# Score, mask and maxima products of an attention kernel on 64-row tiles, with a closer pace of maxima

## The chip, the cores and the metric

One Trainium2 chip, all 8 cores, each with its own part of the work and no exchange between them. The metric is the time in microseconds (us) of the slowest core on the device. One core has TensorE (PE, with PEld for its weight loads), VectorE (DVE), ScalarE (ACT), GpSimd (POOL) and SyncE (SP), which issues most transfers.

## The reference

x has shape (2, 2048, 256). Three layers follow one another, each added to x:

```python
x = x + 0.5 * ffn(layernorm(x))     # 8 experts of 256 x 256; an expert counts where its gate is over 0.5
x = x + attention(layernorm(x))     # 16 heads of 16, causal; queries and keys pass through gelu and partly rope
x = x + 0.5 * ffn(layernorm(x))
scores = einsum('bhqd,bhkd->bhqk', q, k) / 4;  attn = softmax(causal scores);  out = attn @ v
```

## The kernel before, in words

Four cores share one of the two batches. Each has all 2048 keys (16 tiles of 128) and 512 queries of its own, 32 out of each key tile's rows, so the causal work is the same on every core. The first layer runs on gathered rows, in two units of 128; a branch (`more_than_fast`) with further units is entered only if more rows than that are chosen. Then the blocks of keys, values and queries are made, and the attention runs in 4 head groups of 4 heads; the last layer follows on the core's own 512 queries.

Two heads make a pair. `ks` and `qs` hold a pair's operands on 128 partitions: head 0 of the pair on partitions 0 to 63, head 1 on 64 to 127. On each half 48 rows carry the split parts of one head, two more carry the negated row maximum (high and low part) against rows of ones, and the rest is zero. `qs` has two versions of each query block (index x): in the one the lower half is zero, in the other the upper, so that a product over all 128 rows gives the scores of one head.

A softmax row needs its maximum ahead of the scores. The maxima of group g + 1 run between the scores of group g:

- A maxima product (`maxima`, line 1083) multiplies 128 queries by 512 keys of one head into one of three PSUM banks (4, 5, 7) in turn. VectorE reads the bank to one number a row (line 1476; line 1479 where the causal mask is added), and the bank is free again. A group has 40, 16 of them masked.
- After a group's 40 comes `m_fold`: VectorE folds the maxima (line 1533) and rounds them (1536), GpSimd takes the low part (786). Then `m_turn`: TensorE turns them (1204), VectorE copies them (`mrow`, 1542), and SyncE stores them into the spare rows of `qs` (613). The group's first scores wait for that store (1210).
- Scores (line 1217): for a unit of one or two key tiles and one pair, one product for each key tile and head, head 0 into bank 2p and head 1 into bank 2p + 1, heads alternating; then one mask product for each head (1220). ScalarE takes the exponential of both banks at once (902). The next scores of that pair wait for it.
- Values (line 1233): for each key tile and head 17 columns of weights (16 of values, one of ones) into 17 partitions of bank 6, the four heads at partitions 0, 32, 64 and 96, so each on column tiles of its own. They come two units behind the scores.

Groups 0 to 2 take 9 units (key tile 0; pairs (1, 15) to (7, 9); key tile 8), so that all but two have 512 columns for a head; group 3 takes 16 units of one tile (512, 480, ... 32 columns), so that its output tiles end early. Beside group 3 and after it the steps `t_turn` to `t_mask` finish the attention of each query tile (turn, projection, normalise, logits, gate) and the last layer's products (1301) follow.

The order on TensorE is written out ahead by `attention_steps`, a planner with a clock for each engine. `take` emits a maximum: 0.22 us on the clock of TensorE and, as the pace, 0.6 on VectorE's. `fill(cost)` adds the cost of a score or value step to TensorE's clock and emits maxima as long as VectorE's clock is less than 0.8 ahead. A score step costs `unit.width * 2 / 2400 + 0.1`, a value step `unit.width * 2 / 1200 + 0.05`. All engines follow this one order.

Of the kernel before, what the change touches and what calls it, by code (L numbers as in the profile page):

```python
# [23 lines left out]
P = 128  # L24
# [6 lines left out]
BLK = TPB * P  # L31
NBLK = NT // TPB
SHARE = CORES // B
OWN = P // SHARE
OWN_BLK = TPB * OWN
Q = NT * OWN
# [8 lines left out]
HALF = P // 2  # L45
# [6 lines left out]
CHUNKS = NE // 2  # L52
RING_OWN = 4
LAG = 2
BY = 6
SHARED = (4, 5, 7)
K_BANKS = ((4, 5), (2, 3))
# [45 lines left out]
def attention_steps():  # L103
# [14 lines left out]
    last = max_steps(0, [QT - 2])[PLACED[QT - 1][2]:] + max_steps(0, [QT - 1])  # L118
    start = len(last) - 4 * NBLK
# [7 lines left out]
    clock = {"pe": 0.0, "dve": 0.0, "act": 0.0}  # L127
# [4 lines left out]
    def take():  # L132
        step = later.pop(0)
        order.append(step)
        if step[0] == "m_fold":
            clock["dve"] += 0.6
            turns.append((clock["dve"] + 1.5, ("m_turn", step[1])))
        else:
            clock["pe"] += 0.22
            clock["dve"] = max(clock["dve"], clock["pe"]) + 0.6  # L140

    def stage():

# [85 lines left out]
    slot, filled, used = 0, {}, {}  # L229
# [39 lines left out]
def build_program(nc, shapes):  # L269
# [9 lines left out]
    with ExitStack() as ctx:  # L279
# [7 lines left out]
        psum = ctx.enter_context(nc.psum_tensor("psum", [P, 8, BLK], F32))  # L287
# [3 lines left out]
        mask_left = sb("mask_left", [P, P], BF16)  # L291
        mask_right = sb("mask_right", [P, OWN], BF16)
# [52 lines left out]
        mask_q = sb("mask_q", [P, BLK])  # L345
# [105 lines left out]
        fs = semaphores("fs", EXPERTS)  # L451
# [23 lines left out]
        c_slot = sem("c_slot")  # L475
# [21 lines left out]
        Y = NE + 2  # L497
# [14 lines left out]
        def first_columns(bank, unit):  # L512


            if len(unit.tiles) == 1:
                return bank[:, 0:OWN].unsqueeze(1)
            second = unit.tiles[1][1]
            return bank.rearrange("p (s c) -> p s c", c=OWN)[:, 0:second // OWN + 1:second // OWN, :]
# [7 lines left out]
        def kpair(g, p):  # L526
            return ks[g // 2][:, g % 2 * PAIRS + p, :]

        def qpair(g, p):
            return qs[g // 2][:, g % 2 * PAIRS + p, :, :]  # L530
# [424 lines left out]
        def _(pe):  # L955
# [67 lines left out]
            def chosen_units(f, units):  # L1023
                def turn(u):
                    pe.wait_ge(f[f"gathered{u % 2}"], 16 * (u // 2 + 1))
                    after(pe, f["y"], Y * (u - 1))
                    for k in range(KT):
                        last = pe.transpose(psum[:, 6 + u % 2, k * P:(k + 1) * P], gxn[:, u % 2, k * P:(k + 1) * P], ident[:, :])
                    last.then_inc(f["turned"], 1)

                experts_tensor(f, units, turn, lambda u, x, k: (xh_a, xl_a)[x][:, u % 2, k, :], lambda u: (f["low"], u + 1))
# [26 lines left out]
            chosen_units(ff, len(FAST_UNITS))  # L1058
            with pe.If(more_than_fast(pe)):
                chosen_units(fs, len(MORE_UNITS))  # L1060

            pe.wait_ge(s_w, 16 * WEIGHTS)

# [10 lines left out]
            def maxima(e):  # L1074
                _, g, h, a, c, slot = e
                if g == 0:
                    pe.wait_ge(bs["stacked"], 2 * a + 2)
                    pe.wait_ge(bs["query"], 2 * a + 2)
                elif g == G // 2:
                    pe.wait_ge(bs["stacked"], 2 * STACKS + 4)  # L1080
                    pe.wait_ge(s_zero, 4)
                bank_free(slot.before)
                pe.matmul(psum[:, slot.bank, :], qpair(g, h // 2)[:, h % 2, a * P:(a + 1) * P],  # L1083
                          kpair(g, h // 2)[:, c * BLK:(c + 1) * BLK], start=True, stop=True).then_inc(c_slot, 1)

            def bank_free(reader):

# [88 lines left out]
            for e in STEPS:  # L1176
# [22 lines left out]
                elif e[0] == "m_turn":  # L1199
                    _, g, slot = e  # L1200
# [6 lines left out]
                elif e[0] == "scores":  # L1207
# [6 lines left out]
                    after(pe, c_exp, count_scores(g, i, p) - 2)  # L1214
                    for j, at in unit.tiles:
                        for x in range(2):
                            pe.matmul(psum[:, 2 * p + x, at:at + Q - OWN * j], kpair(g, p)[:, j * P:(j + 1) * P],  # L1217
                                      qpair(g, p)[:, x, OWN * j:Q], start=(at == 0), stop=False, skip_group_check=True)
                    for x in range(2):
                        last = pe.matmul(first_columns(psum[:, 2 * p + x, :], unit), mask_left[:, :],  # L1220
                                         mask_right[:, :].unsqueeze(1).to_broadcast([P, len(unit.tiles), OWN]),
                                         start=False, stop=True, skip_group_check=True)
                    last.then_inc(c_scores, 1)
                elif e[0] == "pv":
# [387 lines left out]
def masks(j, place):  # L1612

    import numpy as np
    query = (np.arange(P) // OWN) * P + OWN * j + np.arange(P) % OWN
    key = (np.arange(BLK) // P) * P + place[np.arange(BLK) % P]
    mask_q = np.where(key[None, :] <= query[:, None], np.float32(0), np.float32(MASKED))  # L1620
    left, right = np.zeros((HALF, P), np.float32), np.zeros((HALF, OWN), np.float32)
    left[np.arange(OWN), np.arange(OWN)] = 1
    left[OWN] = place > OWN * j + OWN - 1
    right[:OWN] = np.where(np.arange(OWN)[:, None] > np.arange(OWN)[None, :], np.float32(MASKED), np.float32(0))
    right[OWN] = MASKED
    return mask_q, np.concatenate([left, 0 * left]), np.concatenate([right, 0 * right])


# [57 lines left out]
```

## Time and profile before

| | |
|---|---|
| median of 3 runs | 311.3 us (311.18 to 313.75) |
| profiled execution | 310.95 us |
| its span on the slowest core (first to last instruction) | 309.5 us; all cores 305.8 to 309.5 |
| busy, share of the span | PE 88%, PEld 56%, DVE 62%, ACT 46%, POOL 21% |
| share of the chain that ended last | PE 76%, DVE 10%, DMA 4%, POOL 4%, issue 4%, ACT 2% |
| maxima products, line 1083 | 160, 62.5 us busy |
| score products, line 1217 | 256, 53.2 us busy |
| mask products, line 1220 | 172 records, 19.4 us busy |
| value products, line 1233 | 512 records, 38.5 us busy |
| readings of maxima, lines 1476 and 1479 | 160, 62.2 + 42.2 us busy |

The profile is of one execution, on its slowest core (core 3). Busy times of PE are of matmuls that overlap one another: the distance from start to start is the better measure. A row of the timeline merges neighbours of one kind (x4: four of them); in brackets stands the idle time ahead of the first and what ended it.

### The profile page before, as it was taken

To read this page: it belongs to the slowest core of one execution; us is meant where nothing else is said; L and a number is where in the kernel's file an instruction comes from. 1 tells how busy PE (TensorE), PEld (TensorE's weight loads), DVE (VectorE), ACT (ScalarE), POOL (GpSimd) and SP (SyncE) were. 2 spreads that over 40 slices of the span, in tenths; PEclk is the share of its full clock that TensorE was granted. 3 is DMA by queue.
4 is the path that set the end of the run, shared out by engine and by line. 5 is a ranking of instruction groups with operands and counts; after the bars stand their busy time and mean duration, and the time that the engine had idled before them with its cause. 6 is when DMAs were issued, how large, how long until landed. Compare 5 with 4: busy or idle time off the path is not lost.

```text
span 309.5 us, 4795 instructions; the slowest of 8 cores (305.8 to 309.5 us)
## 1 busy us (share of the span) xinstructions
PE 273.4 (88%) x1721; PEld 172.6 (56%) x1721; DVE 192.5 (62%) x498; ACT 143.6 (46%) x213; POOL 64.4 (21%) x96
## 2 busy tenths in 40 slices
PE   4789189648999988989999999999997999989995
PEld 1333137414676765664666567656774446765673
DVE  2570876700457977898888888878881002336774
ACT  0055400004777846876755465545555677511200
POOL 9730050330437646700002100000000000001000
PEclk9979769958999999997999999999999899989998
DMA  5999731126010100003100000000000000000000
GB/s 150 311 284 205 173 123 34 37 71 207 0 70 8 61 0 2 0 0 82 42 0 3 4 0 0 2 5 0 2 0 4 0 2 1 2 0 3 17 27 24
DMA packets 13211, 15.14 MB, mean 49 GB/s; under 512 B 1926, under 2 KB 10638, under 8 KB 13168
## 3 DMA queue, kind: packets, MB, share of 16 engines
q1 hardware_dynamic: 12800, 14.00, 16.9%
q0 software_dynamic: 384, 0.80, 0.9%
q8 instruction: 15, 0.25, 0.3%
q14 instruction: 12, 0.10, 0.1%
HBM read 11.70 MB, written 3.80 MB: 50 GB/s over the span
## 4 chain that ended last, share of the span: by engine, by line
PE 76%; DVE 10%; DMA 4%; POOL 4%; issue 4%; ACT 2%; SPq 0%; POOLq 0%; DVEq 0%
PE psum L1083 13%; PE psum L1217 13%; PE psum L1233 11%; PE psum L1301 8%; PE psum L1002 4%; PE psum L987 3%; PE psum L1139 2%; PE psum L1125 2%; PE psum L1159 2%; PE psum L1093 2%; PE psum L1094 2%; PE psum L959 2%; DMA qs<-mrow 2%; PE psum L1220 2%; DMA gxn<-xn_d,idx 1%
## 5 line engine op out<-in xcount | busy, mean ns | idle before, releaser
L902 ACT ACTIVATE prob<-psum 128x1024 f32<-128x1024 f32 (+15 forms) x86 | 69.3, 846 | 52.7 <-PE psum L1220 52.5
L1476 DVE TENSOR_REDUCE pmax<-psum 128x1 f32<-128x512 f32 x96 | 62.2, 685 | 8.0 <-PE psum L1083 6.5
L1083 PE MATMUL psum<-ks,qs 128*128 128x512 f32 x160 | 62.5, 452 | 2.8 <-DVE pmax L1476 1.1
L1217 PE MATMUL psum<-qs,ks 128*128 128x32 f32 (+15 forms) x256 | 53.2, 321 | 2.1 <-DMA qs<-mrow 2.0
L1217 PEld LDWEIGHTS psum<-qs,ks 128*128 128x128 f32 x256 | 44.6, 193 | 12.8 <-ACT prob L902 5.5
L1479 DVE CUSTOM_DVE_ANT_0 unread_max<-psum,mask_q 128x512 f32<-128x512 f32 x64 | 42.2, 687 | 6.8 <-PE psum L1083 6.4
L1233 PE MATMUL psum<-prob,vg 128*17 128x512 f32 (+15 forms) x512 | 38.5, 405 | 0.0
L1083 PEld LDWEIGHTS psum<-ks,qs 128*128 128x128 f32 x160 | 27.4, 191 | 14.3 <-issue 7.1
L959 PE MATMUL psum<-before,ones_b 128*128 128x512 bf16 x50 | 19.6, 578 | 11.0 <-DMA xn_d<-xn,idx 6.4
L1301 PE MATMUL psum<-wet_r,ks 128*128 128x512 f32 x96 | 26.4, 423 | 0.0
L786 POOL TENSOR_TENSOR mhl<-nmax,mhl 128x16 f32<-128x16 f32 x4 | 0.9, 221 | 97.9 <-DVE mhl L1536 97.9
L1301 PEld LDWEIGHTS psum<-wet_r,ks 128*128 128x128 f32 x96 | 18.1, 197 | 4.7 <-issue 0.9
L1233 PEld LDWEIGHTS psum<-prob,vg 128*17 128x17 f32 x512 | 10.9, 98 | 17.5 <-issue 10.5
L1220 PE MATMUL psum<-mask_right,mask_left 128*128 128x32 bf16 (+1 forms) x172 | 19.4, 192 | 0.0
L959 PEld LDWEIGHTS psum<-before,ones_b 128*128 128x128 bf16 x50 | 6.5, 135 | 22.3 <-issue 16.7
L1503 DVE TENSOR_TENSOR vg<-psum,bv_s 128x256 f32<-128x256 f32 x16 | 6.0, 419 | 16.2 <-PE psum L1139 16.2
L1220 PEld LDWEIGHTS psum<-mask_right,mask_left 128*128 128x128 bf16 x172 | 10.1, 100 | 5.9 <-issue 4.6
L683 POOL TENSOR_TENSOR rstd<-mean_var,eps_s 128x4 f32<-128x4 f32 (+1 forms) x8 | 1.8, 226 | 50.0 <-DVE mean_var L1572 46.9
L755 POOL TENSOR_TENSOR qs<-gel_q,qs 16x512 fp32r<-16x512 f32 x8 | 10.3, 1282 | 5.8 <-ACT qs L891 5.2
L1002 PE MATMUL psum<-wet_r,xh_a 128*128 128x512 f32 x32 | 10.5, 408 | 0.2 <-DVE xl_a L1385 0.2
L1326 DVE BATCH_NORM_STATS2 stats<-xs 128x6 f32<-128x256 f32 x16 | 5.6, 414 | 7.3 <-POOL sel L662 4.6
L1366 DVE SCALAR_TENSOR_TENSOR x_own<-psum,half_mask,x_own 128x256 f32<-128x256 f32 x16 | 7.7, 482 | 3.2 <-PE psum L1301 3.2
(200 smaller groups left out, 392.5 us busy)
## 6 DMA issues: line engine op xcount, KB each, us to landing
xs<-x_dram SPq DMA_DIRECT2D x4, 512.0 KB, 7.5
wet_s<-wet_dram SPq DMA_DIRECT2D x4, 512.0 KB, 10.9
xn_d<-xs SPq DMA_DIRECT2D x4, 512.0 KB, 7.5
xs<-xn_d SPq DMA_DIRECT2D x4, 512.0 KB, 6.6
cos_s<-cos_t_dram SPq DMA_DIRECT2D x4, 256.0 KB
sin_s<-sin_t_dram SPq DMA_DIRECT2D x4, 256.0 KB
x_d<-x_dram SPq DMA_DIRECT2D x1, 512.0 KB, 11.1
x_own<-x_d SPq DMA_DIRECT2D x4, 128.0 KB, 4.2
```

Of the source, the lines that this page charges most:

```text
L755: pool.tensor_tensor(query, gel_q[rows, :, :], query.bitcast(F32), ALU.subtract).then_inc(bs["query"], 1)
L902: act.activation(prob[:, prob_slot(g, i), 2 * p:2 * p + 2, 0:unit.width], psum[:, 2 * p:2 * p + 2, 0:unit.width], ACT.Exp, scale=SCALE).th ...
L959: pe.matmul(psum[:, 7, :], ones_b[:, :], before[:, :].unsqueeze(1).to_broadcast([P, TPB, P]), start=True, stop=True)
L987: last = pe.matmul(psum[0:NE, 4 + n % 2, :], wrt_s[:, k, :], xnT_of(n)[:, k, :], start=(k == 0), stop=(k == KT - 1))
L1002: last = pe.matmul(psum[:, q % RING, :], x_of(u, x, k), wet_r[:, w, k, c * BLK:(c + 1) * BLK], start=(n == 0), stop=(n == 3 * KT - 1))
L1083: pe.matmul(psum[:, slot.bank, :], qpair(g, h // 2)[:, h % 2, a * P:(a + 1) * P], kpair(g, h // 2)[:, c * BLK:(c + 1) * BLK], start=True, ...
L1217: pe.matmul(psum[:, 2 * p + x, at:at + Q - OWN * j], kpair(g, p)[:, j * P:(j + 1) * P], qpair(g, p)[:, x, OWN * j:Q], start=(at == 0), sto ...
L1220: last = pe.matmul(first_columns(psum[:, 2 * p + x, :], unit), mask_left[:, :], mask_right[:, :].unsqueeze(1).to_broadcast([P, len(unit.ti ...
L1233: last = pe.matmul(psum[h * VW:h * VW + VC, 6, OWN * j:Q], vg[:, j, g * HG + h, :], prob[:, prob_slot(g, i), h, at:at + Q - OWN * j], star ...
L1301: last = pe.matmul(psum[:, q % RING_OWN, :], (xh_e, xl_e)[x][:, k, a * P:(a + 1) * P], wet_r[:, w, k, c * BLK:(c + 1) * BLK], start=(n == ...
L1476: dve.reduce_max(best, psum[:, slot.bank, :], AX_X).then_inc(c_read, 1)
L1479: dve.tensor_tensor_reduce(out=unread_max[:, slot.n % 2, :], in0=psum[:, slot.bank, :], in1=mask_q[:, :], scale=1.0, scalar=LOWEST, op0=AL ...
```

## The change

- The scores and masks of groups 1 to 3 take only the 64 rows of their head, as weights and as moving rows: head 0 on rows 0 to 63, head 1 on rows 64 to 127. So do the maxima products of groups 2 and 3 (`g - 1 in ROW_GROUPS`), which run between the scores of groups 1 and 2. Scores of group 0 and maxima of groups 0 and 1 keep 128 rows.
- The mask tables hold their 64 rows twice, where the second half was zero. For group 0's masks, on 128 rows, the masked value is added twice.
- The planner's pace of maxima is 0.56 instead of 0.6.
- In the branch for further units TensorE waits at its end for their sums.

```diff
@@ -52,6 +52,7 @@
 CHUNKS = NE // 2
 RING_OWN = 4
 LAG = 2
+ROW_GROUPS = (1, 2, 3)
 BY = 6
 SHARED = (4, 5, 7)
 K_BANKS = ((4, 5), (2, 3))
@@ -137,7 +138,7 @@
             turns.append((clock["dve"] + 1.5, ("m_turn", step[1])))
         else:
             clock["pe"] += 0.22
-            clock["dve"] = max(clock["dve"], clock["pe"]) + 0.6
+            clock["dve"] = max(clock["dve"], clock["pe"]) + 0.56
 
     def stage():
 
@@ -1058,6 +1059,7 @@
             chosen_units(ff, len(FAST_UNITS))
             with pe.If(more_than_fast(pe)):
                 chosen_units(fs, len(MORE_UNITS))
+                pe.wait_ge(fs["y"], Y * len(MORE_UNITS))
 
             pe.wait_ge(s_w, 16 * WEIGHTS)
 
@@ -1080,8 +1082,9 @@
                     pe.wait_ge(bs["stacked"], 2 * STACKS + 4)
                     pe.wait_ge(s_zero, 4)
                 bank_free(slot.before)
-                pe.matmul(psum[:, slot.bank, :], qpair(g, h // 2)[:, h % 2, a * P:(a + 1) * P],
-                          kpair(g, h // 2)[:, c * BLK:(c + 1) * BLK], start=True, stop=True).then_inc(c_slot, 1)
+                rows = slice(HALF * (h % 2), HALF * (h % 2 + 1)) if g - 1 in ROW_GROUPS else slice(0, P)
+                pe.matmul(psum[:, slot.bank, :], qpair(g, h // 2)[rows, h % 2, a * P:(a + 1) * P],
+                          kpair(g, h // 2)[rows, c * BLK:(c + 1) * BLK], start=True, stop=True).then_inc(c_slot, 1)
 
             def bank_free(reader):
 
@@ -1214,11 +1217,13 @@
                     after(pe, c_exp, count_scores(g, i, p) - 2)
                     for j, at in unit.tiles:
                         for x in range(2):
-                            pe.matmul(psum[:, 2 * p + x, at:at + Q - OWN * j], kpair(g, p)[:, j * P:(j + 1) * P],
-                                      qpair(g, p)[:, x, OWN * j:Q], start=(at == 0), stop=False, skip_group_check=True)
+                            rows = slice(HALF * x, HALF * (x + 1)) if g in ROW_GROUPS else slice(0, P)
+                            pe.matmul(psum[:, 2 * p + x, at:at + Q - OWN * j], kpair(g, p)[rows, j * P:(j + 1) * P],
+                                      qpair(g, p)[rows, x, OWN * j:Q], start=(at == 0), stop=False, skip_group_check=True)
                     for x in range(2):
-                        last = pe.matmul(first_columns(psum[:, 2 * p + x, :], unit), mask_left[:, :],
-                                         mask_right[:, :].unsqueeze(1).to_broadcast([P, len(unit.tiles), OWN]),
+                        rows = slice(HALF * x, HALF * (x + 1)) if g in ROW_GROUPS else slice(0, P)
+                        last = pe.matmul(first_columns(psum[:, 2 * p + x, :], unit), mask_left[rows, :],
+                                         mask_right[rows, :].unsqueeze(1).to_broadcast([rows.stop - rows.start, len(unit.tiles), OWN]),
                                          start=False, stop=True, skip_group_check=True)
                     last.then_inc(c_scores, 1)
                 elif e[0] == "pv":
@@ -1623,7 +1628,7 @@
     left[OWN] = place > OWN * j + OWN - 1
     right[:OWN] = np.where(np.arange(OWN)[:, None] > np.arange(OWN)[None, :], np.float32(MASKED), np.float32(0))
     right[OWN] = MASKED
-    return mask_q, np.concatenate([left, 0 * left]), np.concatenate([right, 0 * right])
+    return mask_q, np.concatenate([left, left]), np.concatenate([right, right])
 
 
 def kernel(L0_attn_x, L0_attn_wq, L0_attn_bq, L0_attn_wqc, L0_attn_bqc, L0_attn_wqr, L0_attn_bqr, L0_attn_wkv,
```

## Rows read from the trace of the kernel before

**Rows 1.** Busy time by stage: stretch, its length, engines' busy time (instructions), clock, DMA

```profile
143.50:174.40 30.90, 30.76 (x247) 20.77 (x246) 25.96 (x61) 16.67 (x18) 2.99 (x5) 0.94 0.14 32
174.40:206.70 32.30, 32.16 (x277) 21.21 (x277) 27.36 (x65) 17.35 (x20) 0.22 (x1) 1.00 0.01 2
206.70:231.10 24.40, 24.40 (x206) 16.10 (x207) 20.85 (x44) 13.52 (x15) 0.00 (x0) 1.00 0.00 1
...
238.30:270.30 32.00, 31.57 (x307) 18.36 (x307) 5.92 (x23) 21.59 (x43) 1.50 (x4) 0.94 0.01 1
```

**Rows 2.** Who waited for whom, 174.4 to 206.7 us: total, times, longest

```profile
DVE unread_max L1479 <- PE psum L1083: 2.7, 6, 0.7
...
DVE pmax L1476 <- PE psum L1083: 1.8, 6, 0.4
```

**Rows 3.** Chain that ended last, 230 to 240 us: start, length, what

```profile
235.05 0.69 DVE mrow L1542
...
235.76 0.60 SPq L613
...
236.40 1.86 DMA qs<-mrow
```

**Rows 4.** Timeline of TensorE at the start of group 3

```profile
238.30 0.73 PE L1217 MATMUL psum<-qs,ks 128*128 128x512 f32 x2 [1.81 <-DMA qs<-mrow]
```

**Rows 5.** TensorE by stretches of 2 us: length, busy (instructions), clock, DMA

```profile
238.00:240.00 2.00, 1.70 (x16) 0.79 0.00 0
240.00:242.00 2.00, 2.00 (x17) 0.50 0.00 0
242.00:244.00 2.00, 2.00 (x18) 0.86 0.00 0
```

**Rows 6.** Line 825, the cast of the first layer's gathered rows

```profile
L825 ACT CAST xh_a<-psum x2: 373/373/373, 45.5 to 46.3; 128x256 fp32r<-128x256 f32 x2
```

**Rows 7.** Timeline of TensorE, one unit of group 1: start, length, line

```profile
186.46 1.06 PE L1233 MATMUL psum<-prob,vg 128*17 128x480 f32 x16
187.44 0.73 PE L1083 MATMUL psum<-ks,qs 128*128 128x512 f32 x2
188.01 0.70 PE L1217 MATMUL psum<-qs,ks 128*128 128x416 f32 x4
188.55 0.23 PE L1220 MATMUL psum<-mask_right,mask_left 128*128 128x64 bf16 x2
188.62 0.48 PE L1083 MATMUL psum<-ks,qs 128*128 128x512 f32 x1
```

**Rows 8.** The same, the second maxima product alone

```profile
187.78 0.39 PE L1083 MATMUL psum<-ks,qs 128*128 128x512 f32 x1
```

**Rows 9.** Timeline of TensorE, the narrowest scores of group 3

```profile
268.82 0.38 PE L1217 MATMUL psum<-qs,ks 128*128 128x32 f32 x2
269.05 0.21 PE L1220 MATMUL psum<-mask_right,mask_left 128*128 128x32 bf16 x2
```

**Rows 10.** Timeline of TensorE, all that runs at 190.16 to 190.20

```profile
189.84 0.40 PE L1083 MATMUL psum<-ks,qs 128*128 128x512 f32 x1
190.16 0.57 PE L1233 MATMUL psum<-prob,vg 128*17 128x448 f32 x4
```

**Rows 11.** Timeline of VectorE in groups 1 and 2

```profile
187.98 1.89 DVE L1476 TENSOR_REDUCE pmax<-psum 128x1 f32<-128x512 f32 x3 [0.34 <-PE psum L1083]
190.04 1.29 DVE L1476 TENSOR_REDUCE pmax<-psum 128x1 f32<-128x512 f32 x2 [0.17 <-PE psum L1083]
...
203.43 0.67 DVE L1542 CAST mrow<-psum 8x512 fp32r<-8x512 f32 x1
204.03 1.26 DVE L1476 TENSOR_REDUCE pmax<-psum 128x1 f32<-128x512 f32 x2
```

**Rows 12.** Timeline of ScalarE, exponentials in groups 2 and 3

```profile
228.44 1.94 ACT L902 ACTIVATE prob<-psum 128x1024 f32<-128x1024 f32 x2 [1.75 <-PE psum L1220]
...
246.88 1.67 ACT L902 ACTIVATE prob<-psum 128x896 f32<-128x896 f32 x2 [0.70 <-PE psum L1220]
```

## The prediction

> **What bounds the kernel now.** I read the busy time by stage first, then who waited for whom in one stage, then the chain of work that ended last, then single products. The stages [rows 1]: between 143.5 and 238.3 us the scores and softmax of head groups 0 to 2 run, with the maxima of the next group laid between them; from 238.3 to 270.3 us group 3 runs without maxima. The reader is to see that TensorE is busy for all of these stretches but a per cent, VectorE for 85% of the second and third, ScalarE for little more than half. That VectorE does not set the pace shows in the waits of the second stretch [rows 2]: it stands 4.5 us there, always for a maxima product. So TensorE bounds, with VectorE some 15% behind it. At the seam to group 3 another chain ends last [rows 3]: the copy of the folded maxima (0.69), SyncE's queue (0.60) and the store into the queries (1.86), for which TensorE stands 1.81 us [rows 4]. After that stand the granted clock is at the lower of its two levels (1.2 instead of 2.4 GHz) for a while [rows 5]: 0.79, 0.50 and 0.86 over three stretches of 2 us, a loss of 0.42 + 1.0 + 0.28 = 1.7 us.
>
> **Parts that cost nothing.** The added wait on the second unit list's sums lies in a branch that runs only with more than two units of chosen rows; two casts of gathered rows were made, so two units ran [rows 6], and the branch isn't entered. The mask tables change on the host, with the same bytes. Group 0's scores and group 1's maxima keep 128 rows.
>
> **Scores and masks on 64 rows.** One product of 512 columns takes 0.23 us from start to start in a row of full products: 187.78 to 188.01 [rows 7, 8], so 0.45 ns a column. Four score products (416, 416, 96, 96) take 0.54 us to the masks, the two masks 0.07 [rows 7]; for 1024 columns that is 0.46 of streaming, the rest weight loads. Where nothing hides a load it shows alone: two products of 32 columns take 0.23 us [rows 9], 0.115 each, hardly any of it streaming. On 64-row tiles the two heads of a pair have weights, rows and PSUM banks of their own, and they stand next to each other in the order. Nothing in this trace runs row tiles, so the gain is bound from both sides. Nearest row: the four heads of a value product sit on four column tiles; four products of 448 columns start within 0.04 us and all end 0.57 us after the first start [rows 10], so there tiles run wholly side by side. Other end: one after the other as now, gain 0. Below that: the same plus changes of tile shape. These cost, by the rows, 0.09 on the way in (maximum to value product 0.32 instead of 0.23, [rows 10]) and 0.11 on the way out (0.34 instead of 0.23, [rows 7, 8]), 0.2 a round. I take side by side, as the column tiles show it.
> Then a pair costs once the wider product: for units of two key tiles (480+32, 448+64, ... 288+224) it saves 0.45 ns times 2688 columns = 1.21, and one load of 0.115 in each of seven units, 0.8; the units of 512 and 256 save 0.23 and 0.115. Sum 2.33 for one pair, 4.65 for a group. Groups 1 and 2: 9.3 us. Group 3 (16 single tiles; from 256 columns up the columns, below that a load): (3456 x 0.45 ns + 7 x 0.115) x 2 = 4.7 us. The masks' 0.07 halves: 36 x 0.03 = 1.0 in groups 1 and 2, 32 x 0.03 = 1.0 in group 3.
> A price that only a page has: the Trainium skill (TensorE: Matmul & The Clock Gate, Part 3) gives 3.07 for four row tiles instead of 4; an estimate by that share would take about a quarter off these gains, 1 us in group 3 and nothing where VectorE bounds.
>
> **Maxima and order.** By the planner's own costs a unit of two key tiles has 1.96 us of scores and values, and each maximum adds 0.22 to TensorE's clock and the pace to VectorE's; n x 0.6 = 1.96 + 0.22 n gives 5.1 maxima a unit, with 0.56 it gives 5.8. Followed to the end, the last maximum of group 3 stands behind the second scores of unit 4 of group 2, not behind the values of that unit with unit 6's scores begun. Until group 1's maxima are done (about 166 us) the same products lie in the same stretch: 0. By the start of group 1's scores 11 maxima of group 2 are placed, not 9, so that start moves from 174.4 to 174.9.
>
> **From there to group 3's scores.** TensorE needed 63.9 us, 1.8 of it standing. Less scores and masks: 62.1 - 9.3 - 1.0 = 51.8, and less still where two maxima run side by side (0 to 69 x 0.115 = 7.9). Now VectorE. 69 maxima, back to back 0.605 each (three in 1.89, two in 1.29, where each record reaches 0.08 into the next) [rows 11]: 41.7. One copy of the folded maxima takes 0.6 (203.43 to 204.03) [rows 11]; the one fold and two turns of the output are put at the same, 2.4 for the four: 44.1. But each value product keeps TensorE from the three maxima banks for 0.98 us, and VectorE stands 0.34 and 0.17 in a unit now [rows 11]. With a faster TensorE I keep 0.3 for each of the 14 value products in this stretch (bounds 0 and 0.5): 4.2, so the last maximum is read 48.3 us in (44.1 to 51.1). TensorE, some 1.3 us ahead of that read, then has 4 value products (0.98, with change of shape 1.1), 8 scores (six 0.4, two 0.3) and the turn of the maxima (0.4): 7.8, less 1.3 = 6.5. ScalarE has seven exponentials in it, six of 1024 columns at 0.97 and one of 512 at some 0.55, 6.4 us [rows 12], and keeps up just so. The store's chain after the turn is 0.69 + 0.60 + 1.86 = 3.2 us [rows 3]; behind that turn TensorE has some 4 us of work, so the stand of 1.8 us is hidden, and the lower clock after it goes too. Group 3 starts at 174.9 + 48.3 + 6.5 = 229.7 instead of 238.3: 8.6 us gained. VectorE bounds this stretch then, and that is why the 10 to 18 us that TensorE saves in it don't all arrive. The waits of maxima products for a bank hold up what is queued behind them on TensorE, scores and values; two units of lag cover that.
>
> **Group 3 and the end.** Saved: 4.7 of scores, 1.0 of masks, 1.7 of lower clock. Taken back: ScalarE needs 1.67 us for two exponentials of 896 columns and stood 0.70 before them [rows 12]; two scores at 0.4 and a value product at 0.9 make 1.7 on TensorE now, so in the first six units ScalarE takes over and keeps 1.0. Eleven steps on full tiles (turns, projection, logits) now lie among 64-row scores: 11 x 0.2 = 2.2 at most, less where a value product lies next to them anyway; I take 1.2 (0 to 2.2). The Trainium skill (TensorEngine Tiling, Tiling Modes) says that a change of tiling mode, not of tile, drains TensorE; by that rule the whole 2.2 falls due, 1.0 more and 298.5, and the change into and out of value products in the rows agrees with it. Net 7.4 - 2.2 = 5.2. The last 39 us keep their products.
> Sum: 8.6 + 5.2 = 13.8 off the profiled execution's 310.95 us (span 309.5), 297.2; that execution lies 0.35 below the median of the runs, so 297.5.
>
> **Rivals.** (1) The 64-row tiles run one after another. Then only the order changes: the last maxima come earlier, the store is hidden (1.8) and the lower clock after it (1.7); changes of shape give some back: 308. For it: products on one engine otherwise run in order, and no row shows row tiles. Against: the column tiles. (2) VectorE's gaps behind value products close, since both maxima after one run side by side: 4.2 more, and 293. For it: three banks. Against: 0.605 x 3 is 1.8 us, and a bank that comes free as a value product begins is filled again 0.98 + 0.11 us and the new product's own 0.5 later [rows 7]. (3) Slower: the granted clock. TensorE stands more often now, and it went to the lower level after its stand at 236.5 [rows 4, 5]. One such stretch costs 1.7 us of TensorE's work; between 167 and 257 us eight of them eat the whole gain, with eleven it would be 316. Against it: the third stretch stands at a clock of 1.00 with VectorE close behind, and a slower TensorE is a busier one, which ends the stretch.
>
> **How the numbers follow.** Forecast 0.70; rival 1 0.13; rival 2 0.10; rival 3 0.07, of which 0.05 is slower by over 1%. A measurement of this kernel tells about 1% (3 us) from no change. The forecast's own terms (gaps 44.1 to 51.1, changes of shape, ScalarE) span 293 to 302; the range reaches from rival 2 to near rival 1: 292 to 306. Faster by over 1% means under 308.2: the forecast, rival 2 and half of rival 1, 0.87; the same 0.08; slower 0.05.
>
> **What would show it.** Right: in group 2's scores two products of a pair start within hundredths of a microsecond; VectorE is busy for some 92% of the stretch from 175 to 223 us; the copy of group 3's fold near 226 instead of 235; no wait for the store into the queries before group 3; the first combined expert product near 257 instead of 270.3; ScalarE's standing in group 3 halved. Wrong: score products of a pair a full stream apart (rival 1); a granted clock below 0.9 anywhere between 175 and 240 (rival 3); TensorE still busy for all of group 1's stretch, which would make it the bound and its changes of shape dearer than taken here.

## The result, and the profile after

The changed kernel takes 301.6 us (median of 4 runs, 300.5 to 302.75), the kernel before 311.6 beside it (311.18 to 313.75): a ratio of 0.967 with a 95% interval of 0.961 to 0.972. The forecast was 297.5 with a range of 292 to 306: the sign and the range held, the size was 4 us too large. The profiled execution took 300.5 us, with a span of 299.0 on the slowest core (core 0) and 296.0 to 299.0 over all cores. One execution is left out of what follows: of two with the order by head and half the reading, one took 307.55 us, with the four cores of one die at a clock of 0.86 to 0.87 and the others at 0.95 to 0.96.

Score products are now line 1221, masks 1225, values 1238, maxima 1086, their readings 1481 and 1484. The chain that ended last, by engine:

```profile
PE 71%; DVE 13%; issue 5%; POOL 4%; ACT 3%; DMA 2%; POOLq 0%; DVEq 0%; ACTq 0%
```

It has 5 points less TensorE, 3 more VectorE and 2 less DMA than before. The busy time by stretch (length; busy time of TensorE, its weight loads, VectorE, ScalarE and GpSimd; clock; DMA), to be held against [rows 1], says it more sharply. The first stretch lies within group 1's scores (176.8 to 207.5 us), the second holds their end and most of group 2's, the third is group 3; below the dots stand 175 to 223 us.

```profile
180.00:202.40 22.40, 21.00 (x198) 11.75 (x198) 21.25 (x53) 13.58 (x14) 0.22 (x1) 1.00 0.01 2
202.40:228.90 26.50, 25.61 (x264) 13.58 (x260) 22.89 (x55) 16.71 (x18) 0.22 (x1) 1.00 0.01 2
233.00:261.20 28.20, 27.11 (x311) 14.11 (x309) 5.91 (x23) 21.57 (x44) 1.50 (x4) 1.00 0.01 1
...
175.00:223.00 48.00, 45.58 (x427) 24.50 (x421) 44.52 (x105) 27.37 (x31) 0.22 (x1) 1.00 0.01 2
```

VectorE is busy for 95% of the first stretch where it was 85%, and TensorE stands where it did not: VectorE has become the bound there, as the runs with half the reading confirm below. The clock is full in all of these stretches. TensorE's timeline of one unit, against [rows 7]:

```profile
191.95 1.06 PE L1238 MATMUL psum<-prob,vg 128*17 128x448 f32 x16
192.94 0.50 PE L1086 MATMUL psum<-ks,qs 64*128 64x512 f32 x2
193.28 0.40 PE L1221 MATMUL psum<-qs,ks 64*128 64x384 f32 x4
193.52 0.20 PE L1225 MATMUL psum<-mask_right,mask_left 64*128 64x64 bf16 x2
193.56 0.48 PE L1086 MATMUL psum<-ks,qs 64*128 64x512 f32 x1
194.31 0.46 PE L1086 MATMUL psum<-ks,qs 64*128 64x512 f32 x1 [0.28 <-DVE pmax L1481]
194.32 0.62 PE L1221 MATMUL psum<-qs,ks 64*128 64x352 f32 x3
```

Two maxima products take 0.34 us to the scores (192.94 to 193.28), as long as the first one alone took before (0.34 with the change of shape, [rows 7, 8]); four scores take 0.24 to the masks (before 0.54), two masks 0.04 (before 0.07). In the records of the trace the two maxima start 4 ns apart (192.942 and 192.946), the wide scores 2 ns, the narrow ones 3 ns. So the tiles run wholly side by side; if a product on 64 rows were merely quicker, the second would start behind the first. The last two rows are new: a maxima product waits for VectorE to free its bank, and the scores behind it wait too.

VectorE's timeline, against [rows 11], and the seam to group 3, against [rows 3, 4] (VectorE, then SyncE's queue and TensorE):

```profile
193.47 3.08 DVE L1481 TENSOR_REDUCE pmax<-psum 128x1 f32<-128x512 f32 x5 [0.24 <-PE psum L1086]
...
225.74 0.69 DVE L1484 CUSTOM_DVE_ANT_0 unread_max<-psum,mask_q 128x512 f32<-128x512 f32 x1
226.35 0.08 DVE L1484 DVE_READ_ACCUMULATOR2_ANT pmax<- 128x1 f32 x1
...
228.92 0.68 DVE L1547 CAST mrow<-psum 8x512 fp32r<-8x512 f32 x1 [1.86 <-PE psum L1207]
```

```profile
229.62 1.25 SPq L614 DMA_DIRECT2D qs<-mrow  x2
...
232.99 0.47 PE L1221 MATMUL psum<-qs,ks 64*128 64x512 f32 x2
```

VectorE keeps gaps behind value products, 0.24 in this row; from group 1's first scores to the last reading there are ten of 0.19 to 0.27 and one of 0.59. Group 3's first scores (232.99) follow the masks before them with no wait for the store.

### The profile page after: what moved, and what is told of

Read it like the earlier page. It is cut to its first block, busy times and chain, and to the rows that moved or that the text cites. A ratio compares the mean times of both kernels' runs of the same rounds, so it can differ in the third digit from the quotient of the medians.

```text
span 299.0 us, 4795 instructions; the slowest of 8 cores (296.0 to 299.0 us)
## 1 busy us (share of the span) xinstructions
PE 258.6 (86%) x1721; PEld 156.0 (52%) x1721; DVE 190.5 (64%) x498; ACT 144.2 (48%) x213; POOL 64.4 (22%) x96
## 4 chain that ended last, share of the span: by engine, by line
PE 71%; DVE 13%; issue 5%; POOL 4%; ACT 3%; DMA 2%; POOLq 0%; DVEq 0%; ACTq 0%
PE psum L1086 12%; PE psum L1238 10%; PE psum L1221 8%; PE psum L1306 7%; PE psum L1003 4%; PE psum L988 3%; DVE pmax L1481 3%; PE psum L1142 2%; PE psum L1128 2%; PE psum L1162 2%; PE psum L1096 2%; PE psum L1097 2%; PE psum L960 2%; DVE unread_max L1484 2%; DMA gxn<-xn_d,idx 2%
## 5 line engine op out<-in xcount | busy, mean ns | idle before, releaser
L903 ACT ACTIVATE prob<-psum 128x1024 f32<-128x1024 f32 (+15 forms) x86 | 70.5, 846 | 41.3 <-PE psum L1225 40.3
L1086 PE MATMUL psum<-ks,qs 128*128 128x512 f32 (+1 forms) x160 | 61.5, 469 | 5.0 <-DVE pmax L1481 2.1
L1481 DVE TENSOR_REDUCE pmax<-psum 128x1 f32<-128x512 f32 x96 | 61.1, 684 | 6.3 <-PE psum L1086 5.9
L1221 PE MATMUL psum<-qs,ks 64*128 64x32 f32 (+24 forms) x256 | 43.4, 331 | 0.9 <-ACT prob L903 0.8
L1086 PEld LDWEIGHTS psum<-ks,qs 128*128 128x128 f32 (+1 forms) x160 | 26.6, 189 | 21.0 <-issue 8.9
L1221 PEld LDWEIGHTS psum<-qs,ks 64*128 64x128 f32 (+1 forms) x256 | 30.6, 188 | 13.0 <-ACT prob L903 6.6
L960 PE MATMUL psum<-before,ones_b 128*128 128x512 bf16 x50 | 17.3, 522 | 11.0 <-DMA xn_d<-xn,idx 6.4
L1306 PE MATMUL psum<-wet_r,ks 128*128 128x512 f32 x96 | 25.2, 407 | 0.0
L1225 PE MATMUL psum<-mask_right,mask_left 64*128 64x32 bf16 (+3 forms) x172 | 20.6, 194 | 0.0
L787 POOL TENSOR_TENSOR mhl<-nmax,mhl 128x16 f32<-128x16 f32 x4 | 0.9, 223 | 90.6 <-DVE mhl L1541 90.6
L1225 PEld LDWEIGHTS psum<-mask_right,mask_left 64*128 64x128 bf16 (+1 forms) x172 | 10.2, 95 | 5.4 <-issue 2.1
L756 POOL TENSOR_TENSOR qs<-gel_q,qs 16x512 fp32r<-16x512 f32 x8 | 10.2, 1280 | 5.8 <-ACT qs L892 5.2
L1003 PE MATMUL psum<-wet_r,xh_a 128*128 128x512 f32 x32 | 10.5, 408 | 0.4 <-DVE xl_a L1390 0.4
```

The source lines that it names most:

```text
L756: pool.tensor_tensor(query, gel_q[rows, :, :], query.bitcast(F32), ALU.subtract).then_inc(bs["query"], 1)
L903: act.activation(prob[:, prob_slot(g, i), 2 * p:2 * p + 2, 0:unit.width], psum[:, 2 * p:2 * p + 2, 0:unit.width], ACT.Exp, scale=SCALE).th ...
L960: pe.matmul(psum[:, 7, :], ones_b[:, :], before[:, :].unsqueeze(1).to_broadcast([P, TPB, P]), start=True, stop=True)
L1003: last = pe.matmul(psum[:, q % RING, :], x_of(u, x, k), wet_r[:, w, k, c * BLK:(c + 1) * BLK], start=(n == 0), stop=(n == 3 * KT - 1))
L1086: pe.matmul(psum[:, slot.bank, :], qpair(g, h // 2)[rows, h % 2, a * P:(a + 1) * P], kpair(g, h // 2)[rows, c * BLK:(c + 1) * BLK], start= ...
L1306: last = pe.matmul(psum[:, q % RING_OWN, :], (xh_e, xl_e)[x][:, k, a * P:(a + 1) * P], wet_r[:, w, k, c * BLK:(c + 1) * BLK], start=(n == ...
```

## Where the time went

Each core's timeline has four marks: the copy of group 0's folded maxima (the first of four `mrow` copies; some expectations below call it the folding of group 1's maxima), the first scores of group 1, the first scores of group 3, the first combined expert product. The copies of the changed kernel, from the view of one tile:

```profile
L1547 DVE CAST mrow<-psum x4: 668/671/678, 141.0 to 228.9; 8x512 fp32r<-8x512 f32 x4
```

| us, profiled execution | before, core 3 | after, core 0 | difference | forecast |
|---|---|---|---|---|
| start to first copy | 139.2 | 141.0 | +1.8 | 0 |
| to group 1's scores | 35.2 | 35.8 | +0.6 | +0.5 |
| to group 3's scores | 63.9 | 56.2 | -7.7 | -9.1 |
| group 3 | 32.0 | 28.2 | -3.8 | -5.2 |
| the rest | 39.2 | 37.8 | -1.4 | 0 |
| span | 309.5 | 299.0 | -10.5 | -13.8 |

The first row is not the change: this mark lies from 138.2 to 141.5 on the cores of before and from 138.5 to 141.4 after. Nor is the last: 37.8 on cores at the full clock in both kernels, and 1.3 more where a stretch at the lower clock falls behind group 3. For the same reason stages are compared below on cores that stay at the full clock: "to group 3" is from the first copy to group 3's first scores, "group 3" from there to the expert product.

| kernel | to group 3 | group 3 | time, ratio to the kernel before timed beside it (95% interval) |
|---|---|---|---|
| before | 97.7 | 30.6 | |
| changed | 90.6 | 28.2 | 301.6, 0.967 (0.961 to 0.972) |
| pace alone | 95.5 | 30.6 | 308.2, 0.989 (0.985 to 0.993) |
| pace, tiles in group 3 | 95.6 | 28.3 | 306.0, 0.984 (0.980 to 0.987) |
| pace, tiles but full maxima | 94.2 | 28.3 | 303.3, 0.975 (0.972 to 0.978) |
| tiles, pace of before | 91.8 | 28.3 | 303.1, 0.973 (0.971 to 0.976) |

So of 9.5 us at the full clock, with the edits added one after the other in the order named here, the pace brings 2.2, scores and masks of group 3 2.3, those of groups 1 and 2 1.4, and the maxima on tiles 3.6. The shares hang on the order: with all tiles in place the pace brings 1.2 (91.8 to 90.6), and maxima on tiles among scores on 128 rows were not run.

## Experiments

**Tiles without the pace.**

```diff
-            clock["dve"] = max(clock["dve"], clock["pe"]) + 0.56
+            clock["dve"] = max(clock["dve"], clock["pe"]) + 0.6
```

> The changed kernel with the planner's pace of 0.6, so the order of before with 64-row tiles. Theory A (in groups 1 and 2 VectorE bounds once the tiles relieve TensorE): the last maximum is read at the same time whatever the pace, and less is left on TensorE behind it, so the time stays within 2 us of the change (299.5 to 303.5, ratio to before 0.963 to 0.975), with some standing for the store ahead of group 3. Theory B (the closer order is what brings the gain): 305 or more, ratio over 0.98.

303.1 us, in theory A's range. The wait for the store is back, and behind it the lower clock on four of eight cores, longest on the slowest (core 1; TensorE by stretches of 2 us):

```profile
230.00:232.00 2.00, 0.98 (x20) 0.40 (x8) 0.37 (x1) 0.65 (x2) 0.00 (x0) 1.00 0.02 4
232.00:234.00 2.00, 1.06 (x8) 0.59 (x12) 0.00 (x0) 0.17 (x1) 0.00 (x0) 0.68 0.02 4
234.00:236.00 2.00, 2.00 (x18) 0.63 (x10) 0.00 (x0) 0.85 (x1) 0.00 (x0) 0.50 0.00 0
```

The wait itself, on core 3 of the same run:

```profile
231.82 0.50 PE L1221 MATMUL psum<-qs,ks 64*128 64x512 f32 x2 [1.96 <-DMA qs<-mrow]
```

It is the pace that hides the store: with 0.6 it is 1.96 on tiles, as 1.81 before [rows 4]. Four cores show the same wait without a fall of the clock, so the wait doesn't bring it each time.

**The pace without tiles**: the kernel before with 0.56 in place of 0.6.

> The kernel before with the pace 0.56 and no tiles. Theory A: TensorE still bounds, only the stand for the store (1.8 us) and the lower clock behind it can go: 308 to 311.5, ratio 0.99 to 1.0. Theory B: most of the 10 us, 302 to 305, ratio under 0.98.

308.2 us, ratio 0.989, so theory A and not B: 2.2 us less to group 3, with no wait for the store there.

**Tiles in group 3 alone**: `ROW_GROUPS = (3,)`, pace 0.56.

> Tiles for group 3's scores and masks alone, pace 0.56; groups 1 and 2 and all maxima on 128 rows. From the two traces group 3 became 2.1 us shorter beside the lower clock, the changes of shape at the output steps included. Theory A: 2 us below the run with the pace alone, 306 to 309. If the changes of shape take back all that the tiles give there: the same as the pace alone, 308 to 311.5. The trace's stretch from group 3's first scores to the first combined product should be 28 to 29 us against 30.4 at full clock before.

306.0 us, theory A: 2.2 below the pace alone. Group 3 takes 28.3, as with all tiles: its gain is its own, 2.3 us at the full clock and not the 3.5 of the forecast.

**Maxima products on all 128 rows**, the rest as changed.

```diff
-                rows = slice(HALF * (h % 2), HALF * (h % 2 + 1)) if g - 1 in ROW_GROUPS else slice(0, P)
+                rows = slice(HALF * (h % 2), HALF * (h % 2 + 1)) if g - 1 in () else slice(0, P)
```

> The changed kernel with all maxima products on 128 rows, so that 64-row scores and full maxima alternate in groups 1 and 2. If a change of tile shape drains TensorE (0.1 each way by the rows, some four more in each of 16 units) and two maxima no longer run side by side: 6 to 10 us given back, 306 to 311. If a change between full and 64-row tiles is free: VectorE goes on bounding, 301 to 304.

303.3 us. By the time alone that is what was expected if the change of shape were free, and 6 to 10 us given back was too much. But at the full clock it takes 94.2 to group 3 instead of 90.6, so 3.6 are given back; the time shows less of it because the changed kernel ran at the lower clock ahead of group 1's scores on three of eight cores of the profiled execution (1.3 us), and this one on none. TensorE's timeline, and its busy time from 176 to 226 us:

```profile
183.41 0.50 PE L1221 MATMUL psum<-qs,ks 64*128 64x448 f32 x4
183.75 0.20 PE L1225 MATMUL psum<-mask_right,mask_left 64*128 64x64 bf16 x2
183.88 0.88 PE L1086 MATMUL psum<-ks,qs 128*128 128x512 f32 x2
```

```profile
176.00:226.00 50.00, 49.89 (x420) 26.43 (x423) 44.21 (x102) 27.82 (x30) 0.22 (x1) 1.00 0.01 1
```

Four scores take 0.34 to the masks instead of 0.24 behind a full product, and the masks 0.13 to the next full one instead of 0.04: 0.1 for each change of shape, and no two maxima side by side. TensorE is busy throughout again: it bounds.

**VectorE relieved, on the changed kernel and on the kernel before.** VectorE reads 256 of the 512 columns of each maxima product; so that no exponential overflows, the scale is an eighth. These two leave out half of each maximum.

```diff
-SCALE = HD ** -0.5
+SCALE = HD ** -0.5 / 8
...
-                    dve.reduce_max(best, psum[:, slot.bank, :], AX_X).then_inc(c_read, 1)
+                    dve.reduce_max(best, psum[:, slot.bank, 0:BLK // 2], AX_X).then_inc(c_read, 1)
```

(and the same columns in the masked reading, line 1484).

> The changed kernel with VectorE reading only 256 of each maxima product's 512 columns (half of the keys are left out of the maxima; the exponentials' scale is an eighth, so that they stay finite). A reading then takes some 0.34 us instead of 0.605. If VectorE bounds groups 1 and 2 of the changed kernel: the stretch from the first copy of the folded maxima to group 3's first scores falls from 90.6 us by 3 to 6, until TensorE bounds, and the time to 295.5 to 299. If TensorE still bounds there: at most 1 us, 300.5 to 302.5.

> The same cut in the kernel before (half of the keys left out of the maxima, the scale an eighth). If TensorE bounds there: at most 1 us in the stretch of 97.7 us, and 309.5 to 311.5. If VectorE's readings set the pace already before: 3 us or more.

Changed: 290.2 us, ratio 0.924 (0.916 to 0.933), 81.9 to group 3, so 8.7 less, more than the 3 to 6 that were expected. Before: 309.3, ratio 0.982 (0.973 to 0.992), 96.0, 1.7 less, of which 1.2 lie ahead of group 1's scores. Busy time in the changed one:

```profile
172.30:212.00 39.70, 39.65 (x425) 22.51 (x425) 27.41 (x105) 26.99 (x30) 0.22 (x1) 1.00 0.01 2
```

VectorE at 69%, TensorE busy throughout. VectorE is the bound of the changed kernel in groups 1 and 2, and not of the one before. From group 1's to group 3's scores this run needs 48.7 us, the changed kernel 56.2: those 7.5 us of TensorE's saving didn't arrive.

**Heads one after the other in the order**: the two loops of the score products exchanged, so that both products of head 0 stand ahead of those of head 1; first on the changed kernel, then with the half reading as well.

```diff
-                    for j, at in unit.tiles:
-                        for x in range(2):
+                    for x in range(2):
+                        for j, at in unit.tiles:
```

> The changed kernel with the score products of a unit ordered by head instead of by key tile: both tiles of head 0, then both of head 1. Group 3's units have one tile and stay as they are. If the gain needs the two heads side by side: only the second product of head 0 overlaps the first of head 1, TensorE loses 0.15 to 0.25 in each of 28 scores of two tiles, of which VectorE's bound hides a part: 303 to 306, group 3 still 28.2 us. If 64 rows alone make a product cheaper: the same as the change, 301 to 302.5.

> The changed kernel with both earlier edits at once: VectorE reads only 256 of the 512 columns of each maxima product (the softmax is scaled by an eighth so that nothing overflows, the output is not the reference's), and in a score step of two key tiles both products of head 0 stand ahead of both of head 1. With whole columns the order of heads cost nothing, since VectorE bounds. Theory 1: tiles run side by side only where neighbours in the order lie on different rows; with VectorE out of the way the order by head costs, for the seven two-tile units of a pair, the narrower product of the first head alone in front of the second head's wide one, so a pair of heads takes longer by up to the narrower width: (32 + 64 + 96 + 128 + 160 + 192 + 224 = 896 columns) x 0.45 ns = 0.4 a pair, 0.8 a group, 1.6 us in groups 1 and 2 at least, and up to 4.6 if nothing overlaps. From the folding of group 1's maxima to group 3's first scores: 83.5 to 86.5 us instead of the 81.9 of the half reading alone. Theory 2: each row tile has a queue of its own, so that the order in which the two heads are issued hardly matters: 81.9 to 82.5 us.

301.8 us with 90.7 to group 3: the 303 to 306 of the first alternative didn't come, but VectorE bounds there and could hide a cost. With the half reading as well TensorE bounds and a cost would show: 292.2 us (one execution) and 81.8, where it was 81.8 to 81.9 over the cores without the exchange. The half reading in the order by head, then which of the four scores run from 181.31 to 181.45, then the usual order:

```profile
181.31 0.40 PE L1221 MATMUL psum<-qs,ks 64*128 64x416 f32 x4
181.54 0.21 PE L1225 MATMUL psum<-mask_right,mask_left 64*128 64x64 bf16 x2
```

```profile
181.31 0.35 PE L1221 MATMUL psum<-qs,ks 64*128 64x416 f32 x2
```

```profile
182.57 0.39 PE L1221 MATMUL psum<-qs,ks 64*128 64x416 f32 x4
182.81 0.21 PE L1225 MATMUL psum<-mask_right,mask_left 64*128 64x64 bf16 x2
```

0.23 and 0.24 for 416, 96, 416, 96 and for 416, 416, 96, 96 columns. In the order by head both wide products run first: the trace's records have them start 7 ns apart (181.308 and 181.315), and the narrow ones 0.18 us later. So head 1's wide product doesn't wait until head 0's narrow one, which stands ahead of it in the order, has begun. The time is theory 2's; that each tile has a queue of its own is a reading of these starts, no more.

**A closer pace still**, 0.52.

> The changed kernel with a pace of 0.52 in the planner instead of 0.56. If VectorE bounds groups 1 and 2 by its own work and the gaps behind value products, a closer order of maxima fills no gap: the stretch from the folding of group 1's maxima to group 3's first scores stays at 90 to 91.5 us and the time within 1 us of the changed kernel, or 1 us worse where TensorE stands at a full bank ahead of scores that ScalarE wants. If the order still holds VectorE back (as 0.6 did by 1.2 us against 0.56), another 1 to 1.5 us come off, 89 to 90.

303.7 us, ratio 0.971 (0.966 to 0.976), 92.4 to group 3, so 1.8 more than at 0.56. From group 1's scores (174.3) to the last copy, and from there to group 3's scores:

```profile
174.30:222.00 47.70, 44.18 (x410) 23.68 (x407) 43.92 (x106) 27.23 (x30) 0.44 (x2) 1.00 0.01 2
222.00:231.30 9.30, 8.89 (x134) 5.00 (x132) 0.68 (x1) 7.93 (x9) 0.00 (x0) 1.00 0.01 4
```

The last copy comes 83.2 us after the first instead of 86.6, but 9.2 us of scores and values then run without maxima instead of 4.1, with VectorE idle. By the whole time the two kernels can't be told apart (the intervals overlap), by the stage they can. Neither expectation held: the closer order does bring the maxima forward, by 3.4 us, and pays more than that, 5.1, at the end. At 0.6 the store is late, at 0.52 the maxima are spent too early.

**Output steps beside value products.**

```diff
-    def fill(cost):
+    def fill(cost, between=False):
...
-        if not later:
+        if not later and not between:
             stage()
...
-                fill(unit.width * 2 / 2400 + 0.1)
+                fill(unit.width * 2 / 2400 + 0.1, p == 1)
```

> The changed kernel, but the planner lays no output step between the scores of a unit's second pair and those of the next unit's first; it may lie only beside value products, ahead or behind. Seven of the steps of group 3 move so. If each step on a full tile among 64-row scores pays a change of shape on the way in and out (0.17 to 0.3 us for both in the changed kernel's rows), a step beside value products pays one of the two less: seven times 0.1 to 0.17, 0.7 to 1.2 us less in group 3, 27.0 to 27.5 us instead of 28.2; the turn of the first mask comes behind the first expert products, which may hold up their sum by a few tenths. Total 0 to 1 us less than the changed kernel. If the changes of shape are no price, or ScalarE bounds group 3, 28.0 to 28.5 us and no change of the total.

302.9 us, ratio 0.966 (0.961 to 0.971), group 3 28.3: no gain. The moved projection, and two steps that now stand (core 1):

```profile
246.68 0.19 PE L1225 MATMUL psum<-mask_right,mask_left 64*128 64x32 bf16 x2
246.80 1.13 PE L1269 MATMUL psum<-wo_s,attT 128*128 128x256 f32 x4
247.86 0.73 PE L1238 MATMUL psum<-prob,vg 128*17 128x320 f32 x8
...
253.13 0.41 PE L1260 MATMUL psum<-ident,att 128*128 128x128 f32 x2 [0.48 <-ACT ks L940]
...
255.11 1.10 PE L1269 MATMUL psum<-wo_s,attT 128*128 128x256 f32 x4 [0.22 <-ACT xnT_other L945]
```

The projection still takes 1.06 to the value product, as it did to scores, so the way out is no cheaper. What a moved step saves is 0.08: the masks ahead of it are followed at once by scores, 0.04 after them, and no longer by a step or a value product, 0.12 after them. The two new waits, 0.70 together, take up all seven of these.

**Tiles in group 0 too**: `ROW_GROUPS = (0, 1, 2, 3)`.

> Group 0's scores and masks and group 1's maxima on 64 rows too. By the same sum TensorE saves 4.65 + 0.5 us in group 0, where it bounds (its stretch between the first two copies of folded maxima is 31 us); VectorE allows some 28. Theory A: 2 to 4 us faster than the change, 298 to 300. If the changes of shape around group 1's first maxima, which stand among full products, take it back: 301 to 303.

302.4 us, ratio 0.964 (0.955 to 0.973), no further gain that can be told, but not because changes of shape took it back: it is 88.1 to group 3 on the one core with a short stretch (3.4 us) at the lower clock, 89.3 to 89.9 on the seven with 6.8 to 10.2 us of it. Core 0 by stretches of 2 us:

```profile
138.00:140.00 2.00, 1.14 (x8) 0.74 (x7) 1.97 (x10) 1.78 (x2) 0.22 (x1) 1.00 0.00 0
140.00:142.00 2.00, 1.54 (x7) 0.74 (x5) 1.67 (x6) 1.08 (x2) 0.00 (x0) 1.00 0.00 0
142.00:144.00 2.00, 1.60 (x4) 0.67 (x4) 2.00 (x7) 1.98 (x2) 0.00 (x0) 1.00 0.04 8
144.00:146.00 2.00, 1.88 (x9) 1.26 (x10) 2.00 (x5) 0.47 (x2) 0.00 (x0) 0.64 0.44 135
146.00:148.00 2.00, 2.00 (x15) 1.59 (x12) 2.00 (x7) 1.79 (x2) 0.00 (x0) 0.50 0.82 158
```

Ahead of the drop TensorE had 1.1 to 1.6 us of work in 2, waiting for VectorE.

**The same, with spare products in the gaps.**

```diff
                 if e[0] == "max":
                     maxima(e)
+                    if e[1] == 1 and e[2] % 2 and not begun:
+                        pe.wait_ge(bs["gel_q"], G * NBLK)
+                        for _ in range(2):
+                            pe.matmul(psum[:, 6, :], mask_left[:, :], mask_right[:, :].unsqueeze(1).to_broadcast([P, BLK // OWN, OWN]), start=True, stop=True)
```

(`begun` turns true at the first scores step.)

> Group 0 on 64-row tiles too, as in the run with_group0, and ten spare products of the mask operands (512 columns, 0.23 us each) into the unused bank 6 ahead of group 0's scores, two behind every second maximum of group 1 that stands there. In with_group0 TensorE was busy for 1.1 to 1.6 us of each 2 us from 138 to 144 us, where maxima wait for VectorE alone, and the granted clock was at the lower level for 6.8 to 10.2 us after that on seven of eight cores. Theory 1: it is this idleness of TensorE that brings the lower level; with the gaps filled the stretch goes, and from the folding of group 0's maxima to group 3's scores it is 87 to 88.5 us on all cores instead of 89.3 to 89.9, the time 299 to 301 (the changed kernel: 90.6 and 301.6). Theory 2: the lower level comes from the 64-row products themselves that run while maxima and scores wait; then it comes as before, 89.5 to 91.5 us, and the time stays at 302 or goes up by the spare products' 1 us.

299.0 us (297.1 to 300.2, six runs), ratio 0.956 (0.950 to 0.961). From the first copy to group 3 it is 88.0 to 88.1 on all eight cores. Core 1 by stretches of 2 us:

```profile
142.00:144.00 2.00, 2.00 (x10) 0.97 (x7) 1.67 (x6) 0.91 (x2) 0.00 (x0) 1.00 0.00 0
144.00:146.00 2.00, 2.00 (x8) 0.78 (x8) 1.74 (x5) 1.96 (x3) 0.00 (x0) 1.00 0.03 8
146.00:148.00 2.00, 2.00 (x11) 0.87 (x9) 2.00 (x6) 0.60 (x1) 0.00 (x0) 1.00 0.30 75
```

Theory 1 holds: from 138 to 150 us TensorE is busy for 11.6 to 11.8 of the 12 us, and the clock there is 1.00 on all eight cores. The 64-row products, which theory 2 names as the cause, are all still there. The Trainium skill (TensorE: Matmul & The Clock Gate, Part 1) says that activity is what lifts the lower clock; this run agrees, as 0.64 and 0.50 in the stretches from 144 us became 1.00. This is the fastest of the kernels that compute the reference. It was timed beside the kernel before, not beside the changed one; the two ratios' intervals (0.950 to 0.961 and 0.961 to 0.972) touch at their ends, and the stages show where the difference is.

## Why the prediction was right, and where it fell short

**The bound.** Right. VectorE takes over in groups 1 and 2 (44.52 of 48.0 us from 175 to 223, 93%, forecast 92), and half the reading takes 8.7 us off the changed kernel and 1.7 off the one before.

**Tiles side by side.** Right, against rival 1: 0.34 us for two maxima, 0.24 for four scores, starts 2 to 4 ns apart. The sums for it have two slips: a pair's saving adds up to 2.36, not 2.33, and the masks of groups 1 and 2 to 1.1, not 1.0. Neither enters the forecast, as VectorE bounds there. The estimate by the Trainium skill's figure for four row tiles (TensorE: Matmul & The Clock Gate, Part 3) would have taken a quarter off; of two row tiles no row here shows such a loss.

**Group 1's start.** Forecast +0.5, measured +0.6, or +0.7 at the full clock (33.8 to 34.5).

**From there to group 3's scores.** Forecast 54.8, measured 56.2. The term that was mis-sized is the number of readings. 69 maxima products were placed behind group 1's first scores, but VectorE is behind TensorE: it has 71 readings from 176.8 to the end of the last at 226.4, two more at 0.605, 1.2 us. The other terms stand: 71 x 0.605 = 43.0, the small work 2.4, which leaves 49.6 - 45.4 = 4.2 for standing, as the forecast's 4.2. (The trace shows 3.1 us of VectorE's idle time there; most of the rest is the 0.08 by which a reading overlaps the next one, lost at each of a dozen gaps.) Rival 2, the gaps closing, is out. From the last reading to group 3's scores it was 6.6, forecast 6.5.

**What brought it.** The prediction costed scores and masks by TensorE's saving and let VectorE cut it off; it didn't say which edit pays. By the runs scores and masks of groups 1 and 2, with a forecast saving of 10.3 us on TensorE, bring only 1.4 as long as the maxima between them keep 128 rows; TensorE is busy throughout then, with a change of shape between the two kinds each time. Another 3.6 come when the maxima go on tiles too. How much of the 3.6 is the maxima's own pairing and how much the changes of shape that go, no run separates. The hidden store belongs to the pace alone, as the two runs at one edit each show.

**Group 3.** Forecast 5.2 off, measured 3.8. The lower clock after the wait cost 1.4 instead of 1.7 (32.0 on a core with it, 30.6 without). At the full clock 2.4 came of 3.5. The changes of shape were taken too small. Steps of before, then of after (the time to the next row's start is what counts):

```profile
253.95 0.33 PE L1249 MATMUL psum<-ident,osb 128*128 128x128 f32 x1
254.04 0.54 PE L1217 MATMUL psum<-qs,ks 128*128 128x320 f32 x2
...
256.39 1.11 PE L1264 MATMUL psum<-wo_s,attT 128*128 128x256 f32 x4
257.15 0.59 PE L1217 MATMUL psum<-qs,ks 128*128 128x256 f32 x2
```

```profile
245.69 0.33 PE L1254 MATMUL psum<-ident,osb 128*128 128x128 f32 x1
245.95 0.41 PE L1221 MATMUL psum<-qs,ks 64*128 64x320 f32 x2
...
248.03 1.13 PE L1269 MATMUL psum<-wo_s,attT 128*128 128x256 f32 x4
249.09 0.39 PE L1221 MATMUL psum<-qs,ks 64*128 64x256 f32 x2
```

A turn goes from 0.09 to 0.26, a projection from 0.76 to 1.06. Eight steps that end in scores go up by 0.17 to 0.30, 1.7 together; the forecast had 1.2 for all eleven. The rule of the Trainium skill (TensorEngine Tiling, Tiling Modes), that a change of mode drains TensorE, gave 2.2 and is nearer to that. The scores themselves came as forecast: from their starts to the masks' they take 7.3 us in all instead of 12.05, 4.7 less (here and below on cores at the full clock, core 4 before and core 1 after). ScalarE's standing is halved as forecast (10.3 us to 5.7, waits of line 903 for the masks), and TensorE waits for it somewhat longer:

```profile
PEld psum L1221 <- ACT prob L903: 5.8, 13, 0.8
ACT prob L903 <- PE psum L1225: 5.7, 12, 0.9
```

The row for TensorE was 5.2 before. The forecast set 1.0 of saving on masks against 1.0 of waiting for ScalarE, nothing together. From start to start, the time from masks to what follows them rose from 4.1 to 4.5 us in all, and from value products to scores from 7.4 to 7.65: these rows hold both terms, and together they cost 0.7. That and 0.5 of the changes of shape are the 1.1 us that are missing, to within 0.1.

**The clock.** Rival 3 did not come where it was looked for: 1.00 from 175 to 240 us on all eight cores. Its mechanism is real, though: it came with the tiles at the old pace (behind the store) and with group 0 on tiles (behind the gaps of VectorE).

**The sum.** In the profiled execution 10.5 instead of 13.8: 1.4 in groups 1 and 2, 1.4 in group 3, 0.1 at group 1's start, and 0.4 where the two executions differ outside the change (+1.8 ahead, -1.4 behind). So two of its signs came later than said, the last copy at 228.9 instead of near 226 and the first expert product at 261.2 instead of near 257; 1.8 us of that lie ahead of the first copy.

## What to carry to other kernels

When a second engine stands close behind the bound, cost a saving on the bound only up to that engine's own work, count its backlog at the start of the stretch, and ask which edits lessen its gaps. Keep one tile shape in a row of products: here the large saving on the scores brought little until the maxima between them had the same shape, and each step of another shape between them cost about 0.1 us on the way in and as much or more on the way out. And where a faster bound engine begins to stand, look at its granted clock: ten spare products in such gaps took the lower clock away, and the stage with them (88.0 to 88.1 us) was no longer than on the core that had hardly been slowed without them (88.1).

## What the runs showed that was not expected

- Row tiles don't take turns by the order of the instructions: with 416, 96, 416 and 96 columns in order by head, both wide products started first, 7 ns apart, and all four took 0.23 us to the masks, against 0.24 in the alternating order.
- A closer pace of maxima is not better by itself: 0.60, 0.56 and 0.52 give 91.8, 90.6 and 92.4 us to group 3.
- Half the reading took 8.7 us off the changed kernel where 3 to 6 were expected: TensorE needs only 48.7 us from group 1's to group 3's scores, 13.4 less than its 62.1 before. The prediction had allowed 10 to 18 for it.
